# GpSimd's exponential placed behind the second weight's turn, and the token groups one batch later

**Profile.** The page is one execution under the profiler, slowest core; times in us unless marked ns, Lnnn a source line. Parts: engine busy times, 40 slices in busy tenths (PEclk is TensorE's granted clock), DMA queues, the critical chain, the costliest instruction groups (busy, mean ns, idle before and its releaser), DMA issues.

```text
span 1031.2 us, 14744 instructions
## 1 busy us (share of the span) xinstructions
PE 947.7 (92%) x4658; PEld 466.2 (45%) x4658; DVE 693.9 (67%) x1549; ACT 455.6 (44%) x780; POOL 373.4 (36%) x492
## 2 busy tenths in 40 slices
PE   3393589999999999999999999999999999999998
PEld 2151344544544454445445444544545444444443
DVE  6979978676677668676766776586768454444432
ACT  3783453434444444444444444444434455354321
POOL 3899689750192048007401910570084000000000
PEclk9997599999999999999999999999999999999999
DMA  8750122223222333332222224233222233322512
GB/s 270 257 148 13 28 66 63 67 62 67 62 67 61 77 69 88 73 74 66 61 66 61 66 61 94 58 82 87 61 61 62 62 79 90 78 62 62 123 42 62
DMA packets 184548, 81.39 MB, mean 79 GB/s; under 512 B 171840, under 2 KB 175040, under 8 KB 184512
## 3 DMA queue, kind: packets, MB, share of 16 engines
q1 hardware_dynamic: 184512, 80.94, 32.2%
HBM read 18.00 MB, written 20.97 MB: 38 GB/s over the span
## 4 chain that ended last, share of the span: by engine, by line
PE 47%; DVE 21%; ACT 10%; issue 8%; POOL 6%; DMA 4%; SPq 2%; DVEq 0%; ACTq 0%; POOLq 0%
PE psB L418 8%; PE psB L420 8%; PE psB L419 8%; PE psA L402 6%; PE psA L404 6%; PE psA L403 6%; DVE s L819 4%; DMA h_rows_lo<-s_lo 3%; DVE hrow L965 3%; PE psT L437 3%; ACT z L610 3%; DVE prod L811 2%; DVE s_lo L826 2%; DVE prod L807 2%; SPq L276 1%
## 5 line engine op out<-in xcount | busy, mean ns | idle before, releaser
L402 PE MATMUL psA<-w_hi,s_hi 128*128 128x512 f16 x640 | 243.6, 381 | 1.9 <-DVE w_lo L789 1.8
L404 PE MATMUL psA<-w_hi,s_lo 128*128 128x512 f16 x640 | 243.2, 380 | 0.0
L403 PE MATMUL psA<-w_lo,s_hi 128*128 128x512 f16 x640 | 243.2, 380 | 0.0
L418 PE MATMUL psB<-w_hi,z_hi 128*128 128x512 f16 x624 | 237.7, 381 | 3.7 <-DVE w_lo L789 3.7
L419 PE MATMUL psB<-w_lo,z_hi 128*128 128x512 f16 x624 | 237.7, 381 | 0.0
L420 PE MATMUL psB<-w_hi,z_lo 128*128 128x512 f16 x624 | 237.7, 381 | 0.0
L580 ACT ACTIVATE s_hi<-s 128x256 f16<-128x256 f32 x160 | 66.3, 414 | 236.5 <-DVE s L819 235.1
L610 ACT ACTIVATE z<-hrow,row_mean 128x1024 f32<-128x1024 f32 x80 | 91.9, 1148 | 137.6 <-DVE row_mean L946 69.5
L1284 POOL TENSOR_TENSOR zg<-zp,ones 128x80 f32<-128x80 f32 x16 | 6.1, 384 | 352.9 <-PE psT L437 352.8
L953 DVE SCALAR_TENSOR_TENSOR hrow<-psB,ws,hrow 128x512 f32<-128x512 f32 x80 | 59.7, 746 | 84.0 <-PE psB L420 83.8
L826 DVE TENSOR_TENSOR s_lo<-s,s_hi 128x256 f16<-128x256 f32 x160 | 85.3, 537 | 29.4 <-ACT s_hi L580 29.4
(11 more groups left out here) (207 smaller groups left out, 1335.4 us busy)
## 6 DMA issues: line engine op xcount, KB each, us to landing
out<-hrow SPq DMA_DIRECT2D x39, 512.0 KB, 3.1
tok<-in_L_attn_weight SPq DMA_DIRECT2D x8, 512.0 KB, 6.6
tok<-in_L_ffn_w_ortho SPq DMA_DIRECT2D x6, 512.0 KB, 4.2
w_hi<-in_L_ffn_base_packed SPq DMA_DIRECT2D x1, 2048.0 KB, 10.7
s<-in_L_attn_mask SPq DMA_DIRECT2D x3, 512.0 KB, 7.6
z_parts<-in_L_attn_mask SPq DMA_DIRECT2D x3, 512.0 KB, 6.2
idx<-in_x_txt SPq DMA_DIRECT2D x8, 129.0 KB, 3.3
idx<-in_x_txt SPq DMA_DIRECT2D x8, 128.0 KB, 3.2
```

The source lines that it names most:

```text
L402: pe.matmul(psA[:, h, :], hi, wh, start=(k == 0), stop=False)
L403: pe.matmul(psA[:, h, :], hi, wl, start=False, stop=False)
L404: mm = pe.matmul(psA[:, h, :], lo, wh, start=False, stop=(k == KT - 1))
L418: pe.matmul(psB[:, h, :], z_cols[0][:, k, :], wh, start=(k == 0), stop=False)
```

**Old kernel.**

| what | value |
|---|---|
| time, median of 3 runs | 1034.75 us (1034.44 to 1037.29) |
| the profiled execution's own time | 1032.88 us |
| its span | 1031.2 us |
| TensorE (PE) busy | 947.7 us, 92% |
| VectorE (DVE) busy | 693.9 us, 67% |
| ScalarE (ACT) busy | 455.6 us, 44% |
| GpSimd (POOL) busy | 373.4 us, 36% |
| GpSimd idle until TensorE had read a group | 352.8 us, 7 times |

**Computes.**

```python
h = tok(log_dt, x, B, inv_A_real, A_imag, 1024)          # 8 x 128 rows of 1024
#   dt = exp(log_dt); A = -exp(inv_A_real) + 1j*A_imag; dtA = A*dt
#   Cc = B*C*(exp(dtA) - 1)/A;  K = 2*real(sum_n Cc[n]*exp(dtA[n]*l)), l = 0..1023
h = concatenate([h, txt(codebook, x_txt)], axis=1)       # 8 x 512 rows: trigram codes, decayed sum over time
h = h + layernorm(h) @ (attn_weight * block_mask).T      # 1024 x 1024
h = h + layernorm(h) @ ((nibbles(packed) - 8)*scales + w_ortho).T
```

**Modification.** The exponential over 640 elements, and all that follows on GpSimd, now wait until VectorE has written the last part of the second weight (`w_lo[1]` at 16). The norm that ScalarE and VectorE need is worked out ahead of it, and the sines are written to `zr` and `zi` instead of scratch. Group g is read by TensorE in tile 3 of batch g + 1 rather than of batch g, for g up to 5. Group 6 is read at the start of tile 0 of batch 7 (before: tile 3 of batch 6), and group 7 at the end of tile 1 of batch 7 (before: ahead of the second layer in that tile). The counts of `tok_ready` are moved by 2.

```diff
         def group_of(g, j):
-            if isinstance(g, int) and g >= NB - 1:
-                return NB - 1 if (g, j) == (NB - 1, 1) else None
-            return g if j == 3 else None
+            if isinstance(g, int) and g == NB - 1 and j < 2:
+                return NB - 2 + j
+            return g - 1 if j == 3 and (not isinstance(g, int) or 0 < g < NB - 1) else None
...
             def token_group(g):
                 pe.wait_ge(uy_ready, g + 1)
-                after(pe, tok_ready, 2 * g)
+                pe.wait_ge(tok_ready, 2 * g + 2)
...
+                group = group_of(g, j)
+                early, late = (isinstance(g, int) and (g, j) == (NB - 1, n) for n in range(2))
+                if early:
+                    token_group(group)
                 slot(0)
...
-                group = group_of(g, j)
-                if group is not None:
+                if group is not None and not early and not late:
                     token_group(group)
                 if second:
                     layer2(i - 1, 0, (z_hi, z_lo))
...
                 if second:
                     layer2(i - 1, 1, (z_hi, z_lo))
+                if late:
+                    token_group(group)
...
+            act.sem_inc(tok_ready, 2)
...
-                    act.activation(tmp[3], tmp[0], ACT.Sin)
-                    act.activation(tmp[4], tmp[0], ACT.Sin, scale=0.5).then_inc(sines, 1)
+                    act.activation(zr, tmp[0], ACT.Sin)
+                    act.activation(zi, tmp[0], ACT.Sin, scale=0.5).then_inc(sines, 1)
...
-                    dve.wait_ge(tok_ready, 2 * group + 2)
+                    dve.wait_ge(tok_ready, 2 * group + 4)
...
             ts(tmp[0], tmp[0], PI_DOWN, ALU.min, -PI_DOWN, ALU.max)
-            exp(tmp[5], tmp[3], tmp[1], tmp[2], tmp[4])
-
             tt(norm[:, :], ea, ea, ALU.mult)
             tt(tmp[1][:, 0:H2], ai, ai, ALU.mult)
             pool.tensor_tensor(norm[:, :], norm[:, :], tmp[1][:, 0:H2], ALU.add).then_inc(base_ready, 1)
+            pool.wait_ge(w_lo[1], 2 * KT)
+            exp(tmp[5], tmp[3], tmp[1], tmp[2], tmp[4])
             pool.wait_ge(sines, 1)
-            tt(tmp[4], tmp[4], tmp[4], ALU.mult)
+            tt(tmp[4], zi, zi, ALU.mult)
             ts(tmp[4], tmp[4], -2.0, ALU.mult, 1.0, ALU.add)
+            tt(zi, zr, tmp[5], ALU.mult)
             tt(zr, tmp[4], tmp[5], ALU.mult)
-            tt(zi, tmp[3], tmp[5], ALU.mult)
```

More of the change, by code:

```diff
@@ L159, in fusion_kernel @@
                   .rearrange("p (a b) -> p a b", a=KT) for n in range(2)]
+        zr, zi = (zp[:, n, :, :].rearrange("p a b -> p (a b)") for n in range(2))
         NT = LOGS * H2
@@ L1216, in _ @@
             pool.tensor_tensor(norm[:, :], norm[:, :], tmp[1][:, 0:H2], ALU.add).then_inc(base_ready, 1)
+            pool.wait_ge(w_lo[1], 2 * KT)
+            exp(tmp[5], tmp[3], tmp[1], tmp[2], tmp[4])
             pool.wait_ge(sines, 1)
-            zr, zi = (zp[:, n, :, :].rearrange("p a b -> p (a b)") for n in range(2))
-            tt(tmp[4], tmp[4], tmp[4], ALU.mult)
+            tt(tmp[4], zi, zi, ALU.mult)
             ts(tmp[4], tmp[4], -2.0, ALU.mult, 1.0, ALU.add)
+            tt(zi, zr, tmp[5], ALU.mult)
             tt(zr, tmp[4], tmp[5], ALU.mult)
-            tt(zi, tmp[3], tmp[5], ALU.mult)
             br, bi = prm[:, 1, :], prm[:, 2, :]
```

**Estimate beforehand.** VectorE was taken to set the pace from 76 to 112 us, a nearly gapless TensorE from about 144 us; 1034.75 - 10 + 1 + 23 + 1 gave about 1050 us, range 1042 to 1056 us, chance of slower 0.92.

**Outcome.** New time over old: 1.0175, so slower.

The changed kernel takes 1054.3 us (median of 4 runs, 1049.08 to 1057.63), the kernel before 1035.45 us beside it (4 runs). The ratio is 1.0175, with a 95% interval of 1.0129 to 1.0222: slower by 1.3 to 2.2%. The profiled execution took 1057.63 us, the slowest of the four, with a span of 1055.9 us.

A forecast was written before the change was run, and what follows sets the result against it.

The forecast's parts named there:

- The main cause: Start of batch 7: TensorE stands still 22 to 25 us for group 6, 10.5 us being left for 33 to 35.9 us.
- The slow clock behind the pause: After TensorE's pause at the start of batch 7: a slow clock may add 1 or 2 us.
- The early gain: VectorE's weight preparation, 76 to 140 us: without GpSimd beside it about 8 plus 2 to 3 us, taken as 10.
- The price of the moved work: Where the late exponential lands: GpSimd's contention meets a stretch where VectorE has slack, costing about 1 us.
- the late work up to the first group: GpSimd's delayed exponential and what follows: about 93 us until the first token group is wanted, so it should fit.
- The mis-sized term: GpSimd's contention moved to a stretch where VectorE has slack: forecast to cost about 1 us.

**Why the prediction was right about the loss and wrong about one of its terms.**

**The main cause, right.** The prediction had TensorE stand still for 22 to 25 us at the start of batch 7, because GpSimd has one pair of buffers and 10.5 us for a token group that takes 33 to 36 us. The trace shows one wait of 22.2 us there, and GpSimd making group 6 in 32.7 us after 58 us of idling until group 5 was read. This wait is the main cause of the 18.9 us by which the kernel became slower: with group 5 read two tiles sooner, and nothing else moved, the kernel took 1036.54 us against 1054.67 us for the same program without that move, level with the kernel before (ratio 1.0002, 0.9984 to 1.0021). That the late exponential makes GpSimd late for group 6 is ruled out: with the exponential started at once, the wait was again 22.2 us and the kernel took 1058.94 us.

**The slow clock behind the pause, right in kind, a little small.** Forecast were 1 or 2 us. The 32 products behind the pause took 6.17 us against 3.74 us, at a granted clock of 0.65 on average, so 2.4 us.

**The early gain, right.** Forecast were 10 us for taking GpSimd's exponential away from VectorE's preparation. The stretch from the first text product to the last part of the second weight took 52.2 us (80.52 to 132.72) against 63.7 us (76.25 to 139.98): 11.5 us. Ahead of it, from the scale of the first weight on, 1.7 us were lost, so 9.8 us remain. One reading behind the forecast was loose: the 0.74 us that it set against 1.90 us for half a weight row was itself measured beside GpSimd, at 94.61 us, while GpSimd ran an operation with one input (2.13 us from 93.11 us). With GpSimd idle the changed kernel took 0.75 us for it, so the size stood.

**The price of the moved work, wrong.** The step that failed is that the contention "moves to a stretch where VectorE has slack, costing about 1 us". Between tile 2 of batch 0 and the group read of batch 1 the lead shrank from 7.2 to 3.4 us, although two things fell out of this stretch: the read of group 0 with its wait (3.84 and 1.15 us), and a start of tile 2 at the lower clock (7.16 us to its second gather before, 5.52 us after). So some 3.8 + 5.0 + 1.6 = 10.4 us were given back there, not 1 us. The prediction also allowed GpSimd about 93 us for the late work up to the first group; it took 102.6 us (133.55 to 236.11) and fitted because 138.4 us were there (to 271.96). The chain of waits of the changed kernel shows how, at one such place (start, us, what; `s_lo` is the low part of two text tiles):

```profile
233.27 1.95 DVE s_lo L833
...
236.59 4.44 DMA h_rows_lo<-s_lo
...
241.11 1.16 ACT hrow L609
...
242.29 1.30 DVE hrow L972 x2
...
243.80 1.25 ACT z L616 x2
```

VectorE is idle for a quarter of the time there (99.1 us busy of 134.45 us), but not everywhere. The last low part of a pair of tiles (1.95 us beside GpSimd, 0.42 us alone) releases the transposing transfer, and behind that stand the row scaling, the statistics and the residual, which come ahead of the product that TensorE's next gather waits for. TensorE then waited 2.79 us at 247.71 us. At 198.61 us it waited 3.05 us behind the same chain, in which the row scaling took 2.01 us instead of 1.30 us. Behind both waits, of 3 us each in a TensorE that was else busy, its clock fell to the lower of its two levels, and a product took 0.63 us instead of 0.38 us. These are the windows behind the two waits in the changed kernel, and at the same places of the kernel with the exponential not delayed (length, busy us of PE, PEld, DVE, ACT and POOL, granted clock, DMA):

```profile
198.00:204.00 6.00, 5.27 (x17) 1.99 (x18) 5.09 (x16) 2.73 (x6) 5.09 (x16) 0.72 0.00 0
247.00:253.00 6.00, 5.17 (x18) 2.10 (x19) 5.20 (x16) 2.84 (x6) 0.00 (x0) 0.72 0.00 1
```

```profile
203.00:209.00 6.00, 5.31 (x25) 2.36 (x26) 5.09 (x16) 2.73 (x6) 0.00 (x0) 1.00 0.00 0
249.00:255.00 6.00, 5.56 (x27) 2.57 (x28) 5.17 (x16) 2.84 (x6) 0.00 (x0) 1.00 0.01 1
```

With the exponential not delayed GpSimd was idle there: the low part took 0.44 us and the row scaling 1.30 us at both places, TensorE waited 1.08 and 1.13 us, and the clock stayed at the upper level. The whole stretch, from the first gather of tile 2 in batch 0 to the gather ahead of the group read in batch 1, took 126.1 us there and 134.45 us in the changed kernel. An average of slack says nothing of a chain that has none. The times fit: without the delay the changed kernel took 4.6 us more, not the 11.5 us of the early gain. With the exponential late but its polynomial left out, the kernel that reads groups 0 to 5 in tile 2 took 1048.09 us against 1054.06 us, with runs that overlap.

**What upheld the sum.** The forecast was 1050 us, the result 1054.3 us. The loss of 22.2 us was in it at nearly its size. The mis-sized term, 9 us more, was met in part by savings that were not in the sum: the wait for group 0 (1.15 us) and the slow start of tile 2 (1.6 us) that fell out. The profiled execution, at 1057.63 us, was the slowest of the four and 2.6 us late from loading; the median lies 3.3 us below it, so not all that its trace shows too much is in the median. The loss was foreseen by its mechanism, but that the sum came within 5 us of the median is in part luck.

On what slows VectorE, the Trainium skill, page "SBUF — State Buffer", section "Who interferes with whom", states that a VectorE instruction with two inputs in SBUF contends with a GpSimd instruction that reads SBUF, that one with at most one such input (outside some modes) does not, and that the shared pair of ports is an exclusive lock. The traces agree for the most part: the weight half with two SBUF inputs fell from 1.90 to 0.75 us, while the product of which one input lies in PSUM took 0.41 us in both kernels. The weight half of 0.74 us at 94.61 us, beside GpSimd's operation with one input, was not slowed.

**What to carry to other kernels.**

When a producer has a single buffer, a read that is moved sets the start of the next item, so lay out the whole row of reads and check each distance against the producer's time, at the ends of the row above all: here one distance of 10.7 us beside a 33 us item cost 22.2 us of waiting and the whole gain. Work that is moved away from a busy stage is paid for where it lands; look there for the operation that starts a transfer or a chain, not for the share of idle time, and count the slower clock that can follow a new wait. An edit that takes a wait away by shifting a whole series can set up another in every round, so shift only the one item that waits.

**What the runs showed of the hardware that was not expected.**

Reading token groups 0 to 5 one tile sooner, with the same instructions, made each of five batches 4.0 us longer than in the changed kernel (98.1 against 94.1 us), as GpSimd's 33 us then fell on other operations of VectorE. More of this is TensorE's clock than waiting: over the five batches it was idle 7.7 us longer, and its 2322 products took 474.82 us instead of 462.48 us, at a granted clock of 0.97 instead of 1.00.

Even a tiny VectorE operation can take nearly as long as GpSimd's one beside it: in the kernel before, the sum of 8 elements a partition took 1.39 us while a GpSimd product of 1.54 us ran, and 0.17 us in the changed kernel with GpSimd idle. The rows are from VectorE's and GpSimd's timelines of the kernel before, and VectorE's of the changed kernel:

```profile
104.84 1.39 DVE L1114 TENSOR_TENSOR sq<-sq,squares 128x8 f32<-128x8 f32 x1
```

```profile
104.66 1.54 POOL L1174 TENSOR_TENSOR Yb<-Yb,U 128x640 f32<-128x640 f32 x1
```

```profile
102.03 0.17 DVE L1121 TENSOR_TENSOR sq<-sq,squares 128x8 f32<-128x8 f32 x1
```

VectorE's operation ends at 106.23 us and GpSimd's at 106.20 us, so it seems to have been held until the other was done.
